# Gated delta-rule attention layer: 64-row products dealt to four array quadrants, PSUM banks shared anew, new program order

## The edit

Batches 2 and 3 (H = 1) keep their chunk matrices in the other partition half: `place(h, H)` is `hs[h ^ H]`. Gram, k*state, state and output products run over h and H in the inner loops, so that four successive products go to four quadrants; products from different row halves write different banks. Transposes and gram now share the two banks TG, M moves to banks 4 and 6, CH to 5; k*state and state use M[0] and CH, outputs M[1] and Z. VectorE reads the sums and outputs from two banks at once. Gram has two steps on TensorE instead of four, output three parts instead of two. VectorE's waits after the last convolution tap and the last instruction of an inverse part are dropped or moved to the next one's start. `rows` arrives in six transfers instead of four. All five engines' orders are rewritten.

```diff
-        TR, GR, M, CH, Z = bank[2], bank[3], [bank[4], bank[5]], bank[6], bank[7]
-        T2 = [M[0], Z]
+        TG, M, CH, Z = [bank[2], bank[3]], [bank[4], bank[6]], bank[5], bank[7]
+        CS, ZZ, T2 = [M[0], CH], [M[1], Z], [M[0], Z]
+        def place(h, H):
+            return hs[h ^ H]
+        def sums():
+            return sub(ps[:], 4 * 512, (512, 2), (C, 2), (1, C))
+        def outputs():
+            return sub(ps[:], 6 * 512, (D, B), (512, 2), (1, D))
...
             # VectorE
                     for t in (1, 2, 3):
+                        if t > 1:
+                            dve.wait_ge(conv_step, m * 18 + 3 * i + t - 1)
                         nc.vector.scalar_tensor_tensor(out=y[:, :, t:S], in0=p[:, :, 0:S - t], ...)
-                        dve.wait_ge(conv_step, m * 18 + 3 * i + t)
...
-                def gram(m, q, b):
+                def gram(m, q, n):
+                    H, b = n % 2, n // 2 + 2 * (n % 2)
-                    dve.wait_ge(gram_done, m * 4 + b + 1)
+                    dve.wait_ge(gram_done, m * 2 + n // 2 + 1)
-                    nc.vector.tensor_tensor(ATP[:, q, us], GR[:].rearrange("p (u k c) -> p u k c", u=NCH, k=2),
+                    nc.vector.tensor_tensor(ATP[:, q, us], TG[H].rearrange("p (u k c) -> p u k c", u=NCH, k=2),
...
-                    nc.vector.tensor_tensor(Y[:], nV[:, q, chunk(c)], split(CH[:, 0:256], B), ALU.add).then_inc(y_done, 1)
+                    nc.vector.tensor_tensor(by_half(Y[:]), by_half(nV[:, q, chunk(c)]), sums(), ALU.add).then_inc(y_done, 1)
...
             # TensorE
-                def gram(m, q, b):
-                    pe.wait_ge(conv_step, m * 18 + 3 * (3 + b // 2))
-                    wait(pe, atp_done, m * 4 + b)
+                def gram(m, q, n):
+                    if n == 0:
+                        pe.wait_ge(conv_step, m * 18 + 3 * 4)
                         pe.wait_ge(kc_done, m * 10 + 9)
                     else:
+                        pe.wait_ge(atp_done, m * 4 + 2)
                     for w in range(NCH):
-                        for h in range(2):
-                            last = nc.tensor.matmul(GR[hs[h], w * P:w * P + P], kq[hs[h], 0, b, w * C:w * C + C], kq[hs[h], 0:2, b, w * C:w * C + C],
-                                                    start=True, stop=True)
+                        for H in range(2):
+                            for h in range(2):
+                                last = nc.tensor.matmul(TG[H][place(h, H), w * P:w * P + P], kq[hs[h], 0, 2 * H + n, w * C:w * C + C],
+                                                        kq[hs[h], 0:2, 2 * H + n, w * C:w * C + C], start=True, stop=True)
...
                 def ks(m, q, c):
-                    for b in range(B):
-                        for h in range(2):
-                            last = nc.tensor.matmul(CH[hs[h], b * C:b * C + C], kqg[hs[h], q, 0, b * NCH + c, :], St[hs[h], c % 2, b, :], start=True, stop=True)
+                    for n in range(2):
+                        for H in range(2):
+                            for h in range(2):
+                                b = 2 * H + n
+                                last = nc.tensor.matmul(CS[H][place(h, H), n * C:n * C + C], kqg[hs[h], q, 0, b * NCH + c, :], St[hs[h], c % 2, b, :],
+                                                        start=True, stop=True)
...
                 def state(m, q, c):
+                                last = nc.tensor.matmul(CS[H][hs[h], n * C:n * C + C], kd[place(h, H), q, b * NCH + c, :], d[place(h, H), c % 2, b, :],
+                                                        start=True, stop=True)
...
-                def o(m, q, t, flip):
+                def o(m, q, t, part):
+                    def products(bs, cs, of_state, start, stop):
+                        for c in cs:
+                            for b in bs:
+                                for h in range(2):
+                                    lhsT, rhs = (kqg[hs[h], q, 1, b * NCH + c, :], St[hs[h], c % 2, b, :]) if of_state else \
+                                        (ATP[place(h, b // 2), q, b * NCH + c, 1, :], d[place(h, b // 2), c % 2, b, :])
+                                    last = nc.tensor.matmul(ZZ[h][hs[c % 2], b * D:b * D + D], lhsT, rhs, start=start, stop=stop or c == 0)
+                        return last
...
             # ScalarE, writing kc (and vt alike)
-                            nc.scalar.activation(kc_[hs[h], H * HALF + c:H * HALF + HALF:2], split(TR[hs[c], :], 4)[:, :, h * C:h * C + C], ACT.Copy).then_inc(kc_done, 1)
+                            nc.scalar.activation(kc_[place(h, H), H * HALF + c:H * HALF + HALF:2], split(TG[H][hs[c], :], 4)[:, :, h * C:h * C + C], ACT.Copy).then_inc(kc_done, 1)
```

More of the change, by code:

```diff
@@ L70, in sem @@
             return keep.enter_context(nc.semaphore(name))
-        bank = [keep.enter_context(nc.psum_tensor(f"bank{i}", [P, 512], F32)) for i in range(8)]
+        ps = keep.enter_context(nc.psum_tensor("bank", [P, 8 * 512], F32))
         cst = sb("cst", [NCONST])
@@ L309, in step @@
                         ins.then_inc(inv_step, 1)
+                        if at[0] < ends:
+                            dve.wait_ge(inv_step, at[0])
+                    tt = nc.vector.tensor_tensor
+                    if i:
                         dve.wait_ge(inv_step, at[0])
[L312 removed]
                     if i == 0:
@@ L514, in _ @@
[L514 to L537, removed]
@@ L538, in _ @@
-                     9.stats 9.gram.0 7.out.2 7.out.3 9.gram.1 9.ff 9.gram.2 8.hz.1.0 8.hz.1.1 9.gram.3 8.hz.2.0 8.hz.2.1 10.e 8.hz.3.0
-                     8.hz.3.1 10.proj.0 10.proj.1 8.state.0 9.inv.0 8.ks.1 9.inv.1 10.proj.2 8.state.1 8.ks.2 8.norm.0 10.proj.3 8.state.2
-                     8.gated.0 8.ks.3 9.inv.2 8.turn.0 10.proj.4 8.norm.1 10.proj.5 8.out.0 8.gated.1 8.out.1 8.turn.1 10.stats 9.vtr.0
-                     9.vtr.1 10.gram.0 8.out.2 8.out.3 10.gram.1 10.ff 10.gram.2 9.hz.1.0 9.hz.1.1 10.gram.3 9.hz.2.0 9.hz.2.1 11.e
@@ L542, in _ @@
-                     9.hz.3.0 9.hz.3.1 11.proj.0 11.proj.1 9.state.0 10.inv.0 9.ks.1 10.inv.1 11.proj.2 9.state.1 9.norm.0 9.ks.2 11.proj.3
-                     9.state.2 11.proj.4 9.ks.3 9.gated.0 10.inv.2 9.turn.0 9.norm.1 11.proj.5 9.gated.1 9.out.0 9.turn.1 9.out.1 10.vtr.0
-                     11.stats 10.vtr.1 11.gram.0 9.out.2 9.out.3 11.gram.1 11.ff 11.gram.2 12.e 11.gram.3 12.proj.0 10.hz.1.0 11.vtr.0
-                     10.hz.1.1 12.proj.1 10.hz.2.0 10.hz.2.1 12.proj.2 10.hz.3.0 10.hz.3.1 12.proj.3 11.inv.0 10.state.0 12.proj.4 10.ks.1
@@ L546, in _ @@
-                     12.proj.5 10.state.1 12.stats 10.ks.2 11.inv.1 10.norm.0 10.state.2 11.vtr.1 10.ks.3 10.gated.0 11.inv.2 10.turn.0
-                     12.gram.0 10.norm.1 12.gram.1 10.gated.1 10.out.0 10.turn.1 10.out.1 12.gram.2 10.out.2 12.gram.3 12.vtr.0 12.vtr.1
-                     10.out.3 13.proj.0 13.proj.1 11.hz.1.0 11.hz.1.1 12.inv.0 12.inv.1 11.hz.2.0 11.hz.2.1 13.proj.2 11.hz.3.0 11.hz.3.1
-                     13.proj.3 11.state.0 12.inv.2 11.ks.1 13.proj.4 11.state.1 13.e 11.ks.2 11.norm.0 13.stats 11.state.2 11.gated.0
@@ L550, in _ @@
-                     11.ks.3 13.proj.5 11.turn.0 13.gram.0 11.norm.1 13.gram.1 11.gated.1 11.out.0 11.turn.1 13.gram.2 13.gram.3 11.out.1
-                     13.vtr.0 14.proj.0 14.proj.1 11.out.2 11.out.3 13.inv.0 13.vtr.1 14.proj.2 12.hz.1.0 13.inv.1 12.hz.1.1 12.hz.2.0
-                     12.hz.2.1 14.proj.3 12.hz.3.0 12.hz.3.1 14.e 12.state.0 14.proj.4 12.ks.1 13.inv.2 12.state.1 12.norm.0 12.ks.2
-                     14.stats 12.state.2 12.gated.0 12.ks.3 14.proj.5 12.turn.0 14.gram.0 12.norm.1 12.gated.1 14.gram.1 12.out.0 12.out.1
@@ L554, in _ @@
-                     12.turn.1 14.gram.2 14.gram.3 14.vtr.0 12.out.2 15.proj.0 14.vtr.1 12.out.3 15.proj.1 15.e 15.proj.2 13.hz.1.0
-                     13.hz.1.1 13.hz.2.0 13.hz.2.1 15.proj.3 13.hz.3.0 13.hz.3.1 15.proj.4 14.inv.0 13.state.0 14.inv.1 13.ks.1 14.inv.2
-                     13.state.1 13.norm.0 13.ks.2 15.stats 13.state.2 13.gated.0 13.ks.3 15.proj.5 13.turn.0 13.norm.1 15.gram.0 13.gated.1
-                     15.gram.1 13.out.0 13.out.1 13.turn.1 15.gram.2 13.out.2 13.out.3 15.gram.3 12.ff 14.hz.1.0 14.hz.1.1 15.inv.0
@@ L558, in _ @@
[L558 to L561 removed]
+                         "state": state, "norm": norm, "gated": gated, "turn": turn, "out": out, "fold": fold, "fo": fo}, """0.fold 0.proj.0 0.proj.1 0.proj.2 0.proj.3 0.e 0.proj.4 0.stats 0.proj.5 0.gram.0 0.gram.1 1.e 0.ff 0.gram.2 0.gram.3
@@ new lines, in _ @@
+                     1.proj.0 1.proj.1 0.fo.0 1.proj.2 1.proj.3 0.inv.0 1.proj.4 1.stats 1.proj.5 1.ff 1.gram.0 1.gram.1 0.inv.1 0.fo.1
+                     0.inv.2 1.gram.2 1.gram.3 0.vtr.0 1.fo.0 2.ff 0.vtr.1 2.proj.0 2.e 1.fo.1 2.fo.0 3.ff 2.proj.1 2.fo.1 2.proj.2
```

(92 more changed lines are left out.)

346 lines of the change are left out of this document (177 added, 169 removed).

## The computation

```python
def step(Sstate, xs):
    q_t, k_t, v_t, g_t, b_t = xs
    Sstate = Sstate * jnp.exp(g_t)[..., None, None]
    kv = jnp.einsum('bhk,bhkv->bhv', k_t, Sstate)
    delta = (v_t - kv) * b_t[..., None]
    Sstate = Sstate + k_t[..., :, None] * delta[..., None, :]
    o_t = jnp.einsum('bhk,bhkv->bhv', q_t, Sstate)
    return (Sstate, o_t)
# ahead: q, k, v = causal conv (4 taps) of x @ w_qkvz.T, q and k l2-normalised
# behind: o * rsqrt(mean(o*o)) * norm_weight * sigmoid(z), then @ w_out.T
```

## Where the time went without the edit

| | |
|---|---|
| median of 3 runs | 871.12 us (869.72 to 874.53) |
| profiled execution, its own time | 869.75 us |
| its span | 867.9 us |
| PE (TensorE matmul) busy | 799.4 us, 92% |
| PEld (weight load) busy | 551.8 us, 64% |
| DVE (VectorE) busy | 704.1 us, 81% |
| ACT (ScalarE) busy | 323.5 us, 37% |
| POOL (GpSimd) busy | 278.2 us, 32% |
| chain that ended last | PE 52%, DVE 25%, DMA 6%, issue 6% |

### Profiler output for the unedited kernel

How to read it: one execution, slowest core, us unless ns; L and a number is a source line. 1 busy time by engine, 2 the same in 40 slices (tenths; PEclk the granted TensorE clock), 3 DMA queues, 4 the chain that set the end, 5 groups by cost and what they waited for, 6 DMA issues and landing times.

```text
span 867.9 us, 27180 instructions
## 1 busy us (share of the span) xinstructions
PE 799.4 (92%) x11562; PEld 551.8 (64%) x11562; DVE 704.1 (81%) x1224; ACT 323.5 (37%) x737; POOL 278.2 (32%) x186
## 2 busy tenths in 40 slices
PE   1789999989999999999999999999998999999886
PEld 1435466667666666667676676666675676666665
DVE  4797988887988888797889889898988797885545
ACT  3245333433353434342434334343443344343110
POOL 3032312516161424324261323424160706033201
PEclk9989999999999999999999999999999999999999
DMA  8123221405041412314050412314032322311201
GB/s 226 41 56 85 60 45 39 79 2 121 11 105 15 99 20 57 74 31 82 9 117 15 90 41 48 72 40 72 9 61 58 60 71 47 72 20 27 38 3 49
DMA packets 129143, 49.21 MB, mean 57 GB/s; under 512 B 110976, under 2 KB 120576, under 8 KB 128896
## 3 DMA queue, kind: packets, MB, share of 16 engines
q1 hardware_dynamic: 128400, 47.34, 25.1%
q10 hardware_dynamic: 624, 0.15, 0.2%
HBM read 39.85 MB, written 7.60 MB: 55 GB/s over the span
## 4 chain that ended last, share of the span: by engine, by line
PE 52%; DVE 25%; DMA 6%; issue 6%; SPq 5%; POOL 3%; ACT 3%; DVEq 0%; POOLq 0%; ACTq 0%
PE bank L685 14%; DVE kq L241 10%; PE bank L706 4%; PE bank L748 4%; PE bank L775 3%; PE bank L801 3%; PE bank L831 3%; PE bank L773 3%; PE bank L771 3%; PE bank L861 3%; PE bank L812 2%; PE bank L785 2%; PE bank L713 2%; DMA rows<-decay_rows 2%; SPq L637 2%
## 5 line engine op out<-in xcount | busy, mean ns | idle before, releaser
L685 PE MATMUL bank<-xnT,wq 128*128 128x512 f32 x512 | 249.9, 614 | 7.3 <-DVE kq L241 7.3
L241 DVE SCALAR_TENSOR_TENSOR kq<-bank,cw,kq 128x510 f32<-128x510 f32 (+2 forms) x288 | 214.6, 745 | 13.3 <-ACT kq L989 5.3
L685 PEld LDWEIGHTS bank<-xnT,wq 128*128 128x128 f32 x512 | 89.1, 190 | 82.8 <-issue 67.1
L1176 POOL TENSOR_TENSOR Sd<-St,dec 128x256 f32<-128x256 f32 x32 | 22.7, 708 | 327.3 <-DVE St L360 254.0
L989 ACT ACTIVATE kq<-bank,cw 128x512 f32<-128x512 f32 x96 | 65.6, 686 | 141.1 <-PE bank L685 123.2
L1180 POOL TENSOR_TENSOR ost<-ost,cst 128x8 f32<-128x8 f32 x32 | 53.8, 1681 | 133.2 <-DVE ost L372 133.1
L1170 POOL TENSOR_TENSOR kqg<-kq,rows 128x1024 f32<-128x1024 f32 x32 | 78.3, 2467 | 48.5 <-DVE kq L241 40.4
L748 PE MATMUL bank<-kq 64*64 64x128 f32 x1024 | 69.3, 273 | 3.4 <-DVE ATP L291 2.7
L291 DVE TENSOR_TENSOR ATP<-bank,gb 128x512 f32<-128x512 f32 x64 | 44.1, 689 | 32.1 <-PE bank L748 26.8
L748 PEld LDWEIGHTS bank<-kq 64*64 64x64 f32 x1024 | 55.0, 133 | 21.3 <-issue 17.6
L831 PE MATMUL bank<-d,ATP 64*64 64x64 f32 x1024 | 66.4, 228 | 1.8 <-ACT d L1051 1.0
(11 more groups left out here) (130 smaller groups left out, 1320.0 us busy)
## 6 DMA issues: line engine op xcount, KB each, us to landing
rows<-decay_rows SPq DMA_DIRECT2D x64, 256.0 KB, 4.6
wq<-wqkvz_dram SPq DMA_DIRECT2D x16, 512.0 KB, 4.1
inverse_blocks<-UU SPq DMA_DIRECT2D x16, 256.0 KB, 2.1
wguT<-wgu_dram SPq DMA_DIRECT2D x8, 256.0 KB, 4.4
woraw<-wout_dram SPq DMA_DIRECT2D x16, 128.0 KB, 4.2
base_blocks<-ATP SPq DMA_DIRECT2D x128, 16.0 KB, 1.8
UU<-base_blocks SPq DMA_DIRECT2D x16, 128.0 KB, 2.2
U<-inverse_blocks SPq DMA_DIRECT2D x128, 16.0 KB, 2.0
```

What stands on the lines that cost most here:

```text
L241: nc.vector.scalar_tensor_tensor(out=y[:, :, t:S], in0=p[:, :, 0:S - t], scalar=cw[:, m, i // 2, 3 - t:4 - t], in1=y[:, :, t:S], op0=ALU.m ...
L685: last = nc.tensor.matmul(ring[i % 2][:], wq[:, q, kc, i // 2, :], xnT[:, kc, (i % 2) * 512:(i % 2) * 512 + 512], start=kc == 0, stop=kc = ...
```

## Timing with the edit

Run time went down by 3.8%.

The changed kernel takes 840.57 us (median of 4 runs, 834.22 to 844.77) beside 870.42 us for the kernel before (4 runs): the ratio is 0.9619, with a 95% interval of 0.9573 to 0.9664, some 30 us less. The profiled execution took 839.25 us, its span is 837.5 us.

The account below looks back on a forecast made before the run. TensorE was taken to bound the kernel; four quadrants save it 86 us (gram 34, state and k*state 11 each, outputs 30), of which some 50 leave the time, VectorE then binding as much: 819 us, between 790 and 852.

Parts of the forecast that it names:

- That TensorE bound the kernel before: Middle stretch of the kernel before: TensorE bounds, 48.98 of 50.00 us busy, with VectorE at 44.17.
- That four quadrants halve the spacing of starts: Changed products: four even quadrants give half of each spacing, from 51 ns (gram) and 31 ns (k*state, state).
- The overlap of diagonal and crosswise products seen at a seam of the old trace: Between 422.05 and 422.23 us, state and output products start together, up to three within 0.01 us: more quadrants can overlap.
- The sum of TensorE time, 86 us forecast: Over 16 rounds: gram loses 34 us, state and k*state 11 each, outputs 30; TensorE busy from 799 to about 713.
- That waiting gives back part of it: Of the 86 us only some 50 come out of the time; the rest becomes waiting on evacuations and conv steps.
- That this waiting is VectorE's load, which then binds as much as TensorE: After the change, VectorE's 704 us busy, hardly touched, binds as much as TensorE's about 713.
- VectorE's reading of sums between two products: Evacuations: TensorE waits on these and on conv steps (18 of 745 ns a round) for the rest of the 86 us.
- Waits dropped between VectorE's instructions: On VectorE: dropping these waits may give a few us.
- The way to a slower kernel: Tiles sharing a half share a path, four quadrants no faster; new order costs some 10 us: 881 us; slower 0.07.

Follow-up runs that it names:

- two of the edits here: Changed kernel with H outermost in gram, k*state and state: 846.03 us, ratio 0.9637; the same with output products chunk by chunk besides: 844.41 us, ratio 0.9632.

## Looking back

### Why the prediction was right in direction and too large in size

The time fell by 30 us, to 840.57; 819, a gain of 51 to 52, had been forecast, with a range of 790 to 852.

**The main cause.** The measured gain comes from spreading the 64-row products over four quadrants of the array. With the same order of steps, banks and waits but all these products on two quadrants, the kernel took 889.17 us, 1.016 times the kernel before; with four it is 0.962 times. The difference is 48 us, give or take some 7. The 14 us by which the two-quadrant kernel is slower than the one before are in part a fault of that experiment: its output products kept TensorE busy for 82.9 us where the kernel before needs 73.9.

**That TensorE bound the kernel before: right in the main.** It was busy 48.98 of 50 us in a middle stretch, and 69.5 us more TensorE work in the new order of steps cost 48 us of time. But it was not the only limit: taking all transfers of small blocks between gram and inversion out of the kernel before brought 13 us.

**That four quadrants halve the spacing of starts: right.** Spacing fell from 31 to 16 ns for 64 columns and from 51 to 27 for 128. The overlap of diagonal and crosswise products seen at a seam of the old trace was the right sign.

**The sum of TensorE time, 86 us forecast, 56 measured: this term is mis-sized, and this is why the number missed.** It is short by 30 us, the time by some 20. Gram was to lose 34 and lost 33.7; state and k*state 11 each, and lost 10.9 and 9.2. The output products were to lose 30, as half of some 60: their two parts in each half of a round were put at 0.94 us each, but take 1.15, 73.9 us in all. After the change they take 53.8 us, not 30: they run in three parts instead of two, each with its own tail of 0.22 us. For state and k*state the forecast had kept the tails, here not. So they lost 20.1 us.

By groups that makes 73.9 us less (by chance the figure of the outputs' whole time), of which 18 did not come out of TensorE's busy time (worked out from the two traces). First, busy times of groups do not add up where the groups overlap. All the changed products together covered 192.4 us before and 126.9 after, 65.5 less: by groups they had overlapped by 17.8 us in the kernel before, by 9.4 after. Another 2.9 us went the same way between the changed products and the others. Second, the other products took 6.7 us more, 4.5 of them the untouched projections, while the mean granted clock was lower. The forecast had no term for either. That its groups add up to 196 us for the kernel before, near the 192.4 covered, is luck: the output products were put too low by about as much as the groups overlap.

**That waiting gives back part of it: right, and too large.** Of the 86 us only some 50 were to come out of the time, so 36 us were to become waiting. TensorE's time without work rose by 25.5 us.

**That this waiting is VectorE's load, which then binds as much as TensorE: wrong, and this is the step that failed in kind.** With 45 us of convolution work taken from VectorE in the changed kernel, the ratio to the kernel before was 0.960 instead of 0.962: nothing that can be measured. VectorE's reading of sums between two products, which the forecast also named, was not shortened by itself. In its place stands the way of the gram's small blocks to the inversion and back through memory. Without it the changed kernel came to 0.929 of the kernel before, 29 us less; in the kernel before the same edit brought 13. Without it on both sides TensorE's time without work would have risen by 11 us, from 62.0 to 73.0, instead of 25.5. VectorE's idle time before the first step of the inversion rose from 3.9 to 18.8 us, and because it works in order, the sums for TensorE wait behind it. A busy share of 82% in VectorE was read as a limit, where the wait for a DMA was the growing one. The number of these transfers and their latency did not change (16 transfers a round, 2.0 us each to land, carry the inverse back, both before and after). That TensorE's work had merely covered them is not what the traces say: with the new order of steps but two quadrants, and TensorE as busy as before (92%), the wait was 14.2 us already. So the order of steps brought most of this wait. How the 16 us between 13 and 29 divide between the order and the faster products was not tried.

**Clock.** The forecast held no term for it. The mean granted clock went from 0.993 to 0.974: 6 us of full clock missing from 867.9, 22 from 837.5. Its drops follow stretches in which TensorE was idle (0.71 in 10 us after a stretch with 6.08 us busy). How much of the time hangs on it was not tried alone.

**Waits dropped between VectorE's instructions:** a few us were forecast and not tested by themselves. **The way to a slower kernel,** shared paths of the quadrants, is refuted by the spacing. Its other half, that the new order costs some 10 us, is neither shown nor refuted: the two-quadrant kernel lost 14 us (8 to 20), with an estimate of 6 of them from its slower output products.

### What to carry to other kernels

When small products alternate between two quadrants of the array, deal them to all four, and count the gain from the spacing of starts in the trace, keeping each group's drain as a fixed part that is paid anew for every group it is split into. Busy times of groups that overlap do not add up, before or after. When an order of steps is rewritten and time is taken from the engine that binds, look for the waits that this engine covers: a chain of small transfers and an in-order engine that waits on it can bind before the second-busiest engine does. Test a busy engine by taking work from it before calling it a limit. And when an experiment is to undo one part of a change, read from its rows that it did: two of the edits here left much of the overlap in place.

### What the runs showed of the hardware beyond that

- Issue order sets the use of quadrants only loosely. With eight instructions for two quadrants ahead of eight for the other two, a group of 16 took 0.48 us; alternating over four, 0.46; all on two quadrants, 0.68. With 16 and 16 gram instructions of 128 columns it matters: 1.59 us against 1.10, and 1.96 on two quadrants. On two quadrants, 16 instructions took 0.73 us with two products at a time on a quadrant, against 0.68 with one.
- Products that read different row halves can write one bank together, if each writes its own half of the partitions: gram of the kernel before does so, with starts 51 ns apart and 0.27 us for each instruction. In the changed kernel too, what gram, k*state and state keep apart by bank are only the products that write the same half of the partitions.
- Starts of neighbouring lines can stand out of program order across quadrants. In the kernel after, state (L848) stands behind the output part (L863) in the program and begins between its instructions:

```profile
187.76 0.27 PE L848 MATMUL bank<-d,kd 64*64 64x64 f32 x1
187.80 0.28 PE L863 MATMUL bank<-St,kqg 64*64 64x64 f32 x3
```

- SyncE needs 0.45 us at the median to issue one small transfer, so the 16 that carry the inverse take over 7 us of queue time by that figure (an estimate), besides the 2 us of each. In the chain that ended last of the kernel after, the write of the inverse, the start of this run of 16 and its last row, 8.6 us:

```profile
242.73 2.00 DMA inverse_blocks<-UU
244.75 0.33 SPq L665
245.12 0.44 SPq L667
...
252.88 0.45 SPq L668
```
